# Stacks of attention steps 0 and 12 put together in PSUM by products with shifted identities, instead of by a store to DRAM and a load

## The chip, the cores and the metric

One Trainium2 chip, one core. The metric is the device time of one execution in microseconds (us), the median of several runs. The profile is one further execution, with the hardware profiler on.

## The reference, cut to what matters

Five attention layers over x of shape 4 x 256 x 128 (16 heads of 8), each with a residual and a layer norm, then mixtures of experts. The first layer, causal:

```python
q = (x @ Wq).reshape(b, s, h, hd).transpose(0, 2, 1, 3)   # k, v alike; h = 16, hd = 8
scores = jnp.einsum('bhqd,bhkd->bhqk', q, k)
scores = jnp.where(causal[None, None], scores, -jnp.inf)
attn = jax.nn.softmax(scores / np.sqrt(hd), axis=-1)
ctx = jnp.einsum('bhqk,bhkd->bhqd', attn, v).transpose(0, 2, 1, 3).reshape(b, s, d)
return ctx @ Wo + bo
```

Layers 0 to 2 are followed by a feed-forward part and a mixture of 32 experts; layers 3 (a window of 128, with biases) and 4 by a mixture of 8 experts.

## The kernel before, in words

**Steps.** One step is one batch of one layer: 4 x 5 = 20 steps. `SEGMENTS` holds two pipelines, steps 0 to 11 and 12 to 19, with the first mixture between them. In the loop `for lo, hi in SEGMENTS: for i in range(lo - 2, hi + 1)`, which each engine runs (TensorE line 1137, ScalarE 1362, VectorE 1979, GpSimd 2197, SyncE 614), iteration i does three things side by side in 16 slots j: it projects q, k and v of step i + 2, takes scores and row maxima of step i + 1, and exponentials and values of step i. The order on an engine is the order of the code: nothing overtakes.

**Stacks.** q and k are split into three bf16 parts (high by ScalarE, rest by VectorE, middle by ScalarE, low by GpSimd: `low_part`, line 2098). So that one product of two stacks gives all nine cross terms of a head, a stack holds the parts in rows: `stackQ` has the parts of q three times, `stackK` has each part of k repeated; row 72 is the mask (`MASK_ROW`, ones in Q), rows 73 to 75 are the parts of the row maximum (ones in K). Moving the parts from "dimension of all heads on partitions" to "rows of each head" goes by way of DRAM: `store_parts` (line 553) writes q_parts and k_parts, `load_parts` and `load_stacks` (lines 563, 586) read them back, three copies of Q (192 KB each) and K (576 KB). There are three buffers (n % 3). Steps 0 and 12 load heads 0 to 7 ahead of the rest (`in_halves`, line 436).

**Scores.** `score_chunk` (line 722) takes two heads of 128 queries: two products over 73 rows (line 737), and the causal or window mask by one more product (743). VectorE takes row maxima (1472). After 8 chunks it splits them in parts (1492), TensorE transposes them (`turn_max`, line 849), ScalarE copies them to mT (1251), and SyncE sends them to rows 73 to 75 of stackQ (`send_max`, line 598). `exp_chunk` (line 747) takes the scores the other way round with the maximum within (759, 766); ScalarE applies the exponential (1233); `values_unit` multiplies with v, four heads in four column groups of TensorE (780).

**Constant rows.** `set_q_rows` (VectorE, 1973) and `set_k_rows` (GpSimd, 2068) put ones into rows 64 to 75 of each buffer once per segment or once.

**SyncE's order.** In iteration i: `send_max(i, 1)`, `store_parts(i + 2)`, then `load_parts(i + 2)`, then `send_max(i + 1, 0)`. Only at step 12 does the send stand ahead of the load:

```python
                    if i + 2 < hi:
                        store_parts(i + 2)
                        if i + 1 == SEGMENTS[1][0]:
                            send_max(i + 1, 0)
                        load_parts(i + 2)
                    if lo <= i + 1 < hi and i + 1 != SEGMENTS[1][0]:
                        send_max(i + 1, 0)
```

**Between the segments.** GpSimd gathers the outputs of the experts (2165), VectorE weighs and adds them (`combine`, line 1811), which gives x of step 12 and the following steps.

## Time and profile before

| | |
|---|---|
| median of 3 runs | 734.99 us (733.58 to 739.36) |
| profiled execution | 738.91 us, its span 737.2 us |
| TensorE (PE), matmuls | 596.3 us busy |
| VectorE (DVE) | 497.0 us |
| ScalarE (ACT) | 328.5 us |
| GpSimd (POOL) | 197.5 us |
| moved by DMA | 64.68 MB |

The span runs from the first to the last instruction; the time of the execution has some 1.7 us around it. Busy times overlap. PEld is the loading of stationary operands, SPq the queue of SyncE, which issues DMAs. L737 is line 737 of the kernel.

### The profile page before, as it was taken

To read this page: it belongs to the slowest core of one execution; us is meant where nothing else is said; L and a number is where in the kernel's file an instruction comes from. 1 tells how busy PE (TensorE), PEld (TensorE's weight loads), DVE (VectorE), ACT (ScalarE), POOL (GpSimd) and SP (SyncE) were. 2 spreads that over 40 slices of the span, in tenths; PEclk is the share of its full clock that TensorE was granted. 3 is DMA by queue.
4 is the path that set the end of the run, shared out by engine and by line. 5 is a ranking of instruction groups with operands and counts; after the bars stand their busy time and mean duration, and the time that the engine had idled before them with its cause. 6 is when DMAs were issued, how large, how long until landed. Compare 5 with 4: busy or idle time off the path is not lost.

```text
span 737.2 us, 15137 instructions
## 1 busy us (share of the span) xinstructions
PE 596.3 (81%) x5394; PEld 416.4 (56%) x5394; DVE 497.0 (67%) x1751; ACT 328.5 (45%) x698; POOL 197.5 (27%) x249
## 2 busy tenths in 40 slices
PE   4789999999999876849999035899999986438994
PEld 1556655555555545639999013466655543237993
DVE  3767899998888757773435238777989962674434
ACT  2156656666766642303444013466657664003440
POOL 6111111122221234047650674301111000015402
PEclk9999999999999987678999557899999998556998
DMA  4454554323323270016872144433422221002310
GB/s 108 125 119 126 135 130 102 100 63 75 95 74 77 65 236 3 29 24 150 246 205 47 46 121 110 103 70 84 102 60 73 55 67 36 15 5 60 110 31 28
DMA packets 67020, 64.68 MB, mean 88 GB/s; under 512 B 8105, under 2 KB 61026, under 8 KB 64354
## 3 DMA queue, kind: packets, MB, share of 16 engines
q1 hardware_dynamic: 64018, 57.68, 29.9%
q0 software_dynamic: 2928, 6.04, 3.9%
q8 instruction: 43, 0.70, 0.4%
q14 instruction: 31, 0.25, 0.1%
HBM read 51.14 MB, written 12.06 MB: 86 GB/s over the span
## 4 chain that ended last, share of the span: by engine, by line
PE 47%; DVE 22%; issue 11%; DMA 9%; POOL 5%; ACT 3%; SPq 2%; POOLq 0%; DVEq 0%; ACTq 0%
PE ps L759 5%; DMA stackK<-k_parts_dram 5%; PE ps L780 5%; PE ps L1003 5%; PE ps L737 4%; DVE ps L1468 4%; PE ps L766 3%; PE ps L1017 3%; PE ps L1111 2%; PE ps L1074 2%; POOL arena L2165 2%; PE ps L1085 2%; PE ps L794 2%; DVE mx L1472 2%; DMA stackQ<-mT 2%
## 5 line engine op out<-in xcount | busy, mean ns | idle before, releaser
L1233 ACT ACTIVATE arena<-ps 128x512 f32<-128x512 f32 (+1 forms) x320 | 173.4, 553 | 81.5 <-PE ps L766 69.9
L1472 DVE TENSOR_REDUCE mx<-ps 128x2 f32<-128x256 f32 (+1 forms) x192 | 109.8, 596 | 31.9 <-PE ps L743 25.7
L737 PE MATMUL ps<-stackK,stackQ 73*128 73x256 bf16 (+1 forms) x640 | 119.6, 273 | 13.6 <-DMA stackK<-k_parts_dram 9.8
L759 PE MATMUL ps<-stackQ,stackK 76*128 76x256 bf16 (+1 forms) x640 | 118.9, 268 | 6.1 <-DMA stackQ<-mT 5.9
L1468 DVE CUSTOM_DVE_ANT_0 ps<-ps,given 128x256 f32<-128x256 f32 x256 | 101.0, 451 | 4.6 <-PE ps L737 4.0
L780 PE MATMUL ps<-arena,v_aug 128*32 128x256 f32 (+1 forms) x1280 | 95.5, 372 | 1.9 <-ACT arena L1233 1.1
L737 PEld LDWEIGHTS ps<-stackK,stackQ 73*128 73x128 bf16 x640 | 63.6, 102 | 42.9 <-DMA stackK<-k_parts_dram 11.5
L759 PEld LDWEIGHTS ps<-stackQ,stackK 76*128 76x128 bf16 x640 | 51.2, 100 | 61.0 <-issue 25.7
L2139 POOL TENSOR_TENSOR rstd<-var_eps,neg_half 128x2 f32<-128x2 f32 x36 | 25.3, 703 | 200.7 <-DVE var_eps L1529 200.7
L2150 POOL DMA_INDIRECT slot_rows<-x_dram,tok x40 | 44.1, 1103 | 45.0 <-DVE tok L1740 34.9
L2101 POOL TENSOR_TENSOR q_parts<-q_rest,q_parts 128x256 bf16<-128x256 f32 x20 | 13.4, 669 | 135.7 <-ACT q_parts L1225 135.7
L766 PE MATMUL ps<-givenT,ident_b 128*128 128x512 bf16 x128 | 48.9, 382 | 0.0
L780 PEld LDWEIGHTS ps<-arena,v_aug 128*32 128x32 f32 x1280 | 25.3, 108 | 39.3 <-issue 24.0
L1777 DVE TENSOR_TENSOR hT<-xT_all,ps 128x320 f32<-128x320 f32 x32 | 15.6, 487 | 40.5 <-ACT xT_all L1319 39.6
L743 PE MATMUL ps<-tri,ident_b 128*128 128x256 bf16 (+1 forms) x128 | 42.4, 332 | 0.0
L2165 POOL DMA_INDIRECT arena<-slot_y_dram,slot_from x32 | 32.5, 1014 | 30.5 <-DMA slot_y_dram<-y_rows 21.8
L766 PE MATMUL ps<-tri,ident_b 128*128 128x256 bf16 (+1 forms) x128 | 39.8, 311 | 0.0
L1241 ACT ACTIVATE arena<-ps 128x512 f32<-128x512 f32 x40 | 23.9, 597 | 32.3 <-PE ps L780 32.3
L1468 DVE DVE_READ_ACCUMULATOR2_ANT mx<- 128x1 f32 x256 | 35.6, 139 | 0.0
L694 PE MATMUL ps<-ident,X 128*128 128x128 f32 x32 | 8.2, 349 | 30.8 <-DVE X L1544 24.8
L2186 POOL DMA_INDIRECT slot_rows<-x_dram,g_eq x16 | 18.2, 1138 | 42.0 <-DVE g_eq L1910 38.5
L794 PE MATMUL ps<-ident,arena 128*128 128x128 f32 x160 | 25.6, 285 | 3.2 <-ACT arena L1241 1.6
(301 smaller groups left out, 1105.7 us busy)
## 6 DMA issues: line engine op xcount, KB each, us to landing
stackQ<-q_parts_dram SPq DMA_DIRECT2D x54, 192.0 KB
stackK<-k_parts_dram SPq DMA_DIRECT2D x18, 576.0 KB
q_parts_dram<-q_parts SPq DMA_DIRECT2D x60, 64.0 KB
k_parts_dram<-k_parts SPq DMA_DIRECT2D x20, 192.0 KB, 2.1
slot_y_dram<-y_rows SPq DMA_DIRECT2D x32, 80.0 KB
wg_b<-in_L_ffn_wg SPq DMA_DIRECT2D x8, 256.0 KB, 3.9
wu_b<-in_L_ffn_wu SPq DMA_DIRECT2D x8, 256.0 KB, 4.4
wd_b<-in_L_ffn_wd SPq DMA_DIRECT2D x8, 256.0 KB, 5.3
```

The source lines that it names most:

```text
L737: mm = pe.matmul(psM[:, at % 3, j * S:j * S + kw], stackQ[0:KEY_ROWS, buf, h, qb * P:(qb + 1) * P], stackK[0:KEY_ROWS, buf, h, 0:kw], star ...
L743: mm = pe.matmul(psM[:, at % 3, :].rearrange("p (j k) -> p j k", j=2)[:, :, k0:kw], ident_b[:, :], both(tri_cols[:, 2 * P - (kw - k0):2 * ...
L759: mm = pe.matmul(psE[:, at % 3, i * S + q0:(i + 1) * S], stackK[:, buf, h, kb * P:(kb + 1) * P], stackQ[0:ALL_ROWS, buf, h, q0:S], start=n ...
L766: mm = pe.matmul(psE[:, at % 3, :].rearrange("p (i q) -> p i q", i=2)[:, :, q0:q1], ident_b[:, :], both(mask), start=False, stop=True, ski ...
L780: mm = pe.matmul(psO[32 * j:32 * j + 32, g % 2, q0:S], v_aug[:, n % 3, kb, 4 * g + j, :], probsT[:, at % 3, j, q0:S], start=kb == 0, stop= ...
L794: mm = pe.transpose(psM[:, at % 3, i * P:(i + 1) * P], oT[:, half, gg, qb * P:(qb + 1) * P], ident[:, :])
L1003: mm = pe.matmul(psW[:, e % 2, at + h * CAP:at + (h + 1) * CAP] .rearrange("p (j a) -> p j a", a=ROWS), w[:, j, h * P:(h + 1) * P], rows, ...
L1233: act.activation(probsT[:, unit % 3, i:i + 2, q0:S], psE[:, at % 3, :].rearrange("p (h q) -> p h q", h=2)[:, :, q0:S], ACT.Exp, scale=SCAL ...
L1468: mm = dve.tensor_tensor_reduce(scores, scores, given[:, qb, :], 1.0, FLOOR, ALU.add, ALU.max, mx[:, qb, h + j:h + j + 1])
L1472: mm = dve.tensor_reduce(mx[:, qb, h:h + 2], psM[:, at % 3, :].rearrange("p (h k) -> p h k", h=2)[:, :, 0:kw], AX, ALU.max, negate=True)
L2150: pool.indirect_dma_start(out=slot_tiles[:, g % 3 * CT + j, :], out_offset=None, in_=x_dram, in_offset=bass.IndirectOffsetOnAxis(ap=tok0[: ...
L2165: pool.indirect_dma_start(out=y_chosen[b][:, (t - QB * b) * K0 + k, :], out_offset=None, in_=slot_y_dram, in_offset=bass.IndirectOffsetOnA ...
```

## The change

For steps 0 and 12 (`built(n)`) nothing is stored to DRAM or loaded, but for the mask row. `shifts` is an identity of 128 columns with zeros on both sides (640 columns). Its columns h, h + 16, h + 32, ... as the stationary operand pick the 8 dimensions of head h, and where they start sets in which rows of a block of 32 they land. `build_stacks` does this for two heads at a time into one PSUM bank (banks 3 to 6): per head three parts, each in three column groups (rows 0, 32, 64), 18 products of 256 columns; there are 16 banks, 8 for Q and 8 for K. ScalarE copies each bank into the stack (`put_stacks`). For step 0 four banks are built after its projections, and two more after score chunks 1, 3, 5, 7, 9 and 11; for step 12 ten, and two more after chunks 1, 3 and 5. Built stacks have 100 rows: mask in row 96, maxima in 97 to 99. As they leave parts in rows 72 to 95, VectorE and GpSimd set the constant rows again before the buffer's next load (steps 3 and 15). k and v of a built step are projected into banks of their own without two waits. `combine(0)` works tile by tile. `G` lies in part of `hot`.

```diff
+BLOCK = 32
+BUILT_ROWS = NPART * BLOCK
+STACK_ROWS = BUILT_ROWS + 1 + NPART
...
-        ident_b = sb("ident_b", [P, P], BF16)
+        shifts = sb("shifts", [P, (2 * NPART - 1) * P], BF16)
+        ident_b = shifts[:, (NPART - 1) * P:NPART * P]
...
+        BANKS_BUILT = [(0, 0), (0, 1), (1, 0), (1, 1)] + [(c, p) for p in range(2, 8) for c in range(2)]
+        BUILT_FIRST = {SEGMENTS[0][0]: 4, SEGMENTS[1][0]: 10}
+        BUILD_AFTER = {SEGMENTS[0][0]: (1, 3, 5, 7, 9, 11), SEGMENTS[1][0]: (1, 3, 5)}
+        ROWS_AGAIN = 8
...
+                if built(n - 3):
+                    sp.wait_ge(q_rows_ready, 4 if n < SEGMENTS[1][0] else 8)
+                    sp.wait_ge(k_rows_ready, 4 if n < SEGMENTS[1][0] else 5)
...
                     if i + 2 < hi:
-                        store_parts(i + 2)
-                        if i + 1 == SEGMENTS[1][0]:
+                        if not built(i + 2):
+                            store_parts(i + 2)
+                        if built(i + 1):
                             send_max(i + 1, 0)
                         load_parts(i + 2)
-                    if lo <= i + 1 < hi and i + 1 != SEGMENTS[1][0]:
+                    if lo <= i + 1 < hi and not built(i + 1):
                         send_max(i + 1, 0)
...
+            def build_stacks(n, banks):
+
+                for k in banks:
+                    c, pair = BANKS_BUILT[k]
+                    if c == 0 and k < 2:
+                        pe.wait_ge(q_split, n + 1)
+                    if c == 1 and pair == 0:
+                        pe.wait_ge(k_split, n + 1)
+                    if k >= 4:
+                        pe.wait_ge(stack_put, banks_of(n) + k - 3)
+                    parts = (q_parts, k_parts)[c][:, n % 2, :, :]
+                    for j in range(2):
+                        for part in reversed(range(NPART)):
+                            rows = NPART * DH if part == 0 else BLOCK
+                            at = (NPART - 1 - part) * P + 2 * pair + j
+                            for block in range(NPART):
+                                mm = pe.matmul(psS[BLOCK * block:BLOCK * block + rows, k % 4, j * S:(j + 1) * S],
+                                               shifts[:, at:at + NH * (rows - 1) + 1:NH],
+                                               parts[:, part if c == 0 else block, :], start=part == NPART - 1, stop=part == 0,
+                                               skip_group_check=True)
+                    mm.then_inc(put_together, 1)
...
+                if built(n) and c % 2 == 0:
+                    pe.wait_ge(stack_put, banks_of(n) + BANKS_BUILT.index((1, c // 2)) + 1)
...
                             score_chunk(i + 1, chunk)
+                            if built(i + 1) and chunk in BUILD_AFTER[i + 1]:
+                                build_stacks(i + 1, next_banks(i + 1, chunk))
...
+                    act.wait_ge(put_together, banks_of(n) + k + 1)
+                    act.activation((stackQ, stackK)[c][0:BUILT_ROWS, n % 3, 2 * pair:2 * pair + 2, :],
+                                   psS[:, k % 4, :].rearrange("p (h t) -> p h t", h=2), ACT.Copy).then_inc(stack_put, 1)
...
+                        if built(i - 1) and j == ROWS_AGAIN:
+                            dve.wait_ge(exp_done, 16 * i)
+                            set_q_rows(0)
...
+                    if built(i - 1):
+                        pool.wait_ge(k_split, i + 3)
+                        pool.wait_ge(exp_done, 16 * i)
+                        one_rows(0)
+                        pool.wait_ge(k_rows_ready, 4 if lo == 0 else 5)
```

## Rows read from the trace of the kernel before

**Rows 1.** The page: busy times of the engines, and one group of instructions.

```profile
PE 596.3 (81%) x5394; PEld 416.4 (56%) x5394; DVE 497.0 (67%) x1751; ACT 328.5 (45%) x698; POOL 197.5 (27%) x249
...
L1241 ACT ACTIVATE arena<-ps 128x512 f32<-128x512 f32 x40 | 23.9, 597 | 32.3 <-PE ps L780 32.3
```

**Rows 2.** The chain of waits in order of time: start us, us, what.

```profile
15.66 5.13 DMA stackK<-k_parts_dram
...
27.73 5.41 DMA stackQ<-mT
...
65.39 8.09 DMA stackK<-k_parts_dram
...
434.81 5.80 DMA stackK<-k_parts_dram
```

**Rows 3.** Timeline of TensorE: start us, us, instruction, [idle before, releaser].

```profile
13.74 0.66 PE L694 MATMUL ps<-ident,X 128*128 128x128 f32 x2 [0.61 <-DVE v_aug L1456]
...
19.18 1.22 PE L713 MATMUL ps<-Wv,xT 128*128 128x128 f32 x4 [0.93 <-DVE k_rest L1428]
20.84 0.40 PE L737 MATMUL ps<-stackK,stackQ 73*128 73x128 bf16 x2 [0.44 <-DMA stackK<-k_parts_dram]
21.03 0.42 PE L743 MATMUL ps<-tri,ident_b 128*128 128x256 bf16 x1
...
22.10 0.42 PE L743 MATMUL ps<-tri,ident_b 128*128 128x256 bf16 x1
...
30.19 0.42 PE L743 MATMUL ps<-tri,ident_b 128*128 128x256 bf16 x1
...
33.81 0.42 PE L737 MATMUL ps<-stackK,stackQ 73*128 73x128 bf16 x2
...
39.00 0.27 PE L743 MATMUL ps<-tri,ident_b 128*128 128x256 bf16 x1
```

**Rows 4.** Timeline of SyncE's queue, issue of DMAs.

```profile
24.16 1.12 SPq L591 DMA_DIRECT2D stackQ<-q_parts_dram  x3
...
27.73 8.83 SPq L601 DMA_DIRECT2D stackQ<-mT  x2
...
63.79 1.21 SPq L591 DMA_DIRECT2D stackQ<-q_parts_dram  x3
```

**Rows 5.** Timeline of TensorE: products in column groups and what follows them.

```profile
59.36 0.64 PE L780 MATMUL ps<-arena,v_aug 128*32 128x256 f32 x8
59.94 0.39 PE L759 MATMUL ps<-stackQ,stackK 76*128 76x256 bf16 x2
...
462.59 1.08 PE L780 MATMUL ps<-arena,v_aug 128*32 128x256 f32 x8
463.61 0.61 PE L759 MATMUL ps<-stackQ,stackK 76*128 76x256 bf16 x2
```

**Rows 6.** Timelines of VectorE and GpSimd in the first 14 us.

```profile
7.28 1.76 DVE L1975 MEMSET stackQ<- 12x2048 int32 x1 [0.48 <-issue]
...
10.30 0.67 POOL L2101 TENSOR_TENSOR q_parts<-q_rest,q_parts 128x256 bf16<-128x256 f32 x1 [1.27 <-ACT q_parts L1225]
```

**Rows 7.** Around step 12: GpSimd, stretches (busy us per engine, clock, DMA), VectorE.

```profile
431.48 0.67 POOL L2101 TENSOR_TENSOR k_parts<-k_rest,k_parts 128x256 bf16<-128x256 f32 x1 [1.18 <-ACT k_parts L1225]
...
440.00:445.00 5.00, 4.34 (x21) 3.05 (x22) 2.14 (x4) 0.67 (x2) 2.66 (x3) 0.52 0.45 112
445.00:450.00 5.00, 3.35 (x24) 1.93 (x21) 4.20 (x13) 1.50 (x4) 2.35 (x3) 1.00 0.22 59
...
454.32 2.56 DVE L1819 SCALAR_TENSOR_TENSOR ctx_rows<-arena,gate,ctx_rows 128x128 f32<-128x128 f32 x8
```

**Rows 8.** Timelines where steps 3 and 15 are loaded: VectorE, TensorE, SyncE's queue.

```profile
64.66 1.08 DVE L1472 TENSOR_REDUCE mx<-ps 128x2 f32<-128x256 f32 x2
...
73.52 0.29 PE L737 MATMUL ps<-stackK,stackQ 73*128 73x128 bf16 x2 [0.39 <-DMA stackK<-k_parts_dram]
...
491.41 1.20 SPq L591 DMA_DIRECT2D stackQ<-q_parts_dram  x3
```

More of the change, by code:

```diff
@@ L428, in sends_mask, with mask_row, built, stored_until @@
         def sends_mask(n):
-            return n < 3 or KIND[n // B] == KEYS or KIND[(n - 3) // B] == KEYS
+            return n < 3 or built(n) or built(n - 3) or KIND[n // B] == KEYS or KIND[(n - 3) // B] == KEYS
+        def mask_row(n):
+            return BUILT_ROWS if built(n) else MASK_ROW
         def loads_until(n):
-            return sum(NPART + 1 + (sends_mask(j) and not in_halves(j)) for j in range(n % 3, n + 1, 3))
-        def in_halves(n):
+            return sum((0 if built(j) else NPART + 1) + sends_mask(j) for j in range(n % 3, n + 1, 3))
+        def built(n):
             return n in (SEGMENTS[0][0], SEGMENTS[1][0])
-        def first_half_until(n):
-            return (NPART + 2) * (1 if n == SEGMENTS[0][0] else 2)
+        def stored_until(n):
+            return sum(not built(j) for j in range(n + 1))
+        BANKS_BUILT = [(0, 0), (0, 1), (1, 0), (1, 1)] + [(c, p) for p in range(2, 8) for c in range(2)]
+        BUILT_FIRST = {SEGMENTS[0][0]: 4, SEGMENTS[1][0]: 10}
+        BUILD_AFTER = {SEGMENTS[0][0]: (1, 3, 5, 7, 9, 11), SEGMENTS[1][0]: (1, 3, 5)}
+        ROWS_AGAIN = 8
+        def banks_of(n):
+            return len(BANKS_BUILT) * (0 if n == SEGMENTS[0][0] else 1)
+        def next_banks(n, chunk):
+            k = BUILT_FIRST[n] + 2 * BUILD_AFTER[n].index(chunk)
+            return range(k, k + 2)
         def token_bank(b):
@@ L586, in load_stacks @@
-            def load_stacks(n, heads, loaded):
-                buf, par, rows = n % 3, n % 2, NPART * DH
-                cols = slice(heads.start * S, heads.stop * S)
+                        .then_inc(stack_loaded[buf], 16)
+                if built(n):
+                    return
+                rows = NPART * DH
+                sp.wait_ge(q_stored, 16 * NPART * stored_until(n))
                 for o in range(NPART):
-                    sp.dma_start(stackQ[o * rows:(o + 1) * rows, buf, heads, :],
-                                 q_parts_dram[par, :, :, cols].rearrange("d s n -> (d s) n")).then_inc(loaded, 16)
-                sp.wait_ge(k_stored, 16 * (n + 1))
-                sp.dma_start(stackK[0:NPART * rows, buf, heads, :],
+                    sp.dma_start(stackQ[o * rows:(o + 1) * rows, buf, :, :],
+                                 q_parts_dram[par].rearrange("d s n -> (d s) n")).then_inc(stack_loaded[buf], 16)
@@ L1155, in _ @@
                             project_v(i + 2)
+                            if built(i + 2):
+                                build_stacks(i + 2, range(BUILT_FIRST[i + 2]))
                         ff = ff_batch(i, lo)
@@ L1187, in _ @@
                             score_chunk(i + 1, chunk)
+                            if built(i + 1) and chunk in BUILD_AFTER[i + 1]:
+                                build_stacks(i + 1, next_banks(i + 1, chunk))
                             chunk += 1
@@ L1214, in high_part @@
                 act.wait_ge(done, n + 1)
-                if n >= 2:
-                    act.wait_ge(stored, per_step * (n - 1))
+                if n >= 2 and stored_until(n - 2) > 0:
+                    act.wait_ge(stored, per_step * stored_until(n - 2))
                 if n // B == 0:
@@ L1225, in middle_part, with put_stacks @@
                 act.activation(parts[:, n % 2, 1, :], restof[:, n % 2, :], ACT.Copy).then_inc(ready, 1)
+            def put_stacks(n, banks):
+                for k in banks:
+                    c, pair = BANKS_BUILT[k]
+                    if c == 0:
+                        act.wait_ge(q_rows_ready, 1 if n < B else 5)
+                    elif n < B:
+                        act.wait_ge(k_rows_ready, 1)
+                    act.wait_ge(put_together, banks_of(n) + k + 1)
+                    act.activation((stackQ, stackK)[c][0:BUILT_ROWS, n % 3, 2 * pair:2 * pair + 2, :],
+                                   psS[:, k % 4, :].rearrange("p (h t) -> p h t", h=2), ACT.Copy).then_inc(stack_put, 1)
             def exp_chunk(n, j):
@@ L1402, in _ @@
                             copy_max(i + 1, 0)
+                        if j == stage_slot(PROJ_V, i) and early and built(i + 2):
+                            put_stacks(i + 2, range(BUILT_FIRST[i + 2]))
+                        if mid and built(i + 1):
+                            for _ in range(scores_in_slot(i, j)):
+                                if chunk in BUILD_AFTER[i + 1]:
+                                    put_stacks(i + 1, next_banks(i + 1, chunk))
+                                chunk += 1
                         if late and j >= 0:
@@ L1993, in _ @@
                             else:
-                                rest(n, k_hi, k_parts, k_rest, psA, bqk[:, n // B, 1:2], k_resid, k_split)
+                                rest(n, k_hi, k_parts, k_rest, psK if built(n) else psA, bqk[:, n // B, 1:2], k_resid, k_split)
                         if j == stage_slot(PROJ_V, i) and early:
```

84 lines of the change are left out of this document (43 added, 41 removed).

## The prediction

> **What bounds the kernel now.** I read the page first: TensorE is busy 81% of the span, VectorE 67%, ScalarE 45% [rows 1]. That is an average over attention steps and two mixtures, so what counts is which wait ends last in the two stretches that the change touches. For that I read the chain of waits in order of time. In the first 80 us its long pieces are transfers of the stacks and maxima [rows 2]: the K stack of step 0 from DRAM (5.13 us), the first half of step 0's maxima (5.41), later the K stack of step 3 (8.09); in the second segment the K stack of step 12 (5.80). Attention starts as a latency chain. Then I read TensorE's timeline. At the start it prepares step 1 from 13.74 to 20.40 us, underneath the transfer of step 0's stacks; step 0's scores run from 20.84 to 30.6, and the first scores of step 1 come at 33.81 [rows 3]. Last, SyncE's queue: step 1's Q copies are issued from 24.16, **before** step 0's maxima at 27.73 [rows 4].
>
> The rows also show TensorE's clock. The same product of 256 columns (line 743) takes 0.42 us up to 30 us and 0.27 us at 39.00 [rows 3]; the score products show the same step. So the whole start runs at the 1.2 GHz level, although the scores from 20.84 on follow each other closely. In the second segment the scores start as the K stack lands, near 440.6 [rows 2], and the granted clock is 0.52 over 440:445 and 1.00 over 445:450 [rows 7]: about 4 us after the dense stretch begins.
>
> **What the change costs and gives, part by part.**
>
> *One bank of a stack* is 18 bf16 products of 256 columns (2 heads, 3 parts, 3 column groups) and one copy of 96x512 by ScalarE. No row shows it. Nearest is line 780: four products of 32 stationary columns side by side in column groups, 256 columns, f32, eight records. The next instruction starts 1.02 us later at the low clock, 0.58 at the high one [rows 5]. Four passes of 256 columns make 0.85 and 0.43 us, so the groups do run side by side, and about 0.15 us is left for two rounds of weights. A bank has six rounds: 6 x 0.213 = 1.28 us if the weights are hidden, 6 x (0.213 + 0.075) = 1.73 if not; at the high clock 0.64 to 1.09. I take 1.5 and 0.88, the middle. If the groups didn't overlap it would be 18 x 0.213 = 3.84 us. The copy is a 128x512 form of 0.60 us [rows 1]: below the products, so ScalarE does not pace it.
>
> The Trainium skill, in "TensorE: Matmul & The Clock Gate", Part 3, gives three column tiles of 32 a measured speedup of 2.38 over one after another. By it a bank would be an estimated 18 x 0.213 / 2.38 = 1.61 us, and the time below about 1.5 us longer (14 banks).
>
> *Step 0 up to its first score.* Removed: the store, the load and 5.13 us of landing. The projections of k and v have banks of their own now and drop two waits, so k's split is no later than before. Added: four banks on TensorE. The first can start at 11.05, once GpSimd has split q [rows 6], and the four end at 11.05 + 4 x 1.5 = 17.05. But the preparation of step 1 (13.74 to 20.40, with the wait for its first projection some 6.5 us of ping-pong between four engines) stands behind them in TensorE's order, no longer under a transfer. So scores start at 17.05 + 6.5 = 23.5, not 20.84: the removed wait had work beneath it, and the net is 2.7 us later.
>
> *Step 0's scores.* Two more banks follow chunks 1, 3, 5, 7, 9 and 11. The transposition of the maxima (slot 9) stands behind ten chunks and ten of these banks. At the low clock a pair of chunks is 22.10 - 21.03 = 1.07 us [rows 3]: 5 x 1.07 + 10 x 1.5 = 20.4, so it comes at 43.9, and the maxima are ready (call it t_s) 0.8 us later, at 44.7. If the clock rises after 4 us of dense work, at 27.6, it is 23.5 + 4.1 + 4 x (0.54 + 1.76) + 0.8 = 37.6. If it rises at about 38.7, as here, 42.4. Before, t_s was 27.73.
>
> *The move in SyncE's queue.* In the loop of line 614, `send_max(0, 0)` now stands ahead of `load_parts(1)`. It waits for t_s, and the five DMAs of step 1's load (mask, three Q copies, K) wait behind it. Who needs them: step 1's first scores, TensorE's second item in slot 0 of step 0. A load takes 9.7 us from its first Q issue to the product that waits for it (63.79 [rows 4] to 73.52 [rows 8]). With 0.78 for the send and 0.57 for the mask the scores of step 1 start at t_s + 11.05 instead of 33.81: a delay of t_s - 22.8. That is 14.8, 19.6 or 21.9 us for the three clocks; I take 17, between the first two. From below, 1.28 us per bank at the low clock (four end at 16.2, scores at 22.7) and 0.64 at the high one from there give t_s = 22.7 + 2.7 + 6.4 + 0.7 = 32.5: 9.7 us. From above, 1.73 per bank at the low clock adds 14 x 0.23 = 3.2 to 21.9: 25.
>
> *Steps 3 and 15 reuse the built buffer.* A built K stack leaves parts in rows 72 to 95, so VectorE and GpSimd set rows 64 to 99 to ones again, and `load_parts(3)` waits for both, as does `load_parts(15)`. The memset of 12x2048 takes VectorE 1.76 us [rows 6]; the new one has the same columns in more partitions, and I take the same. It stands in VectorE's order behind slot 8 of step 1, whose row maximum ends at about 65.7 [rows 8], so it ends at 67.5; GpSimd, free after k's split, is done sooner. SyncE issued the first Q copy at 63.79 and now can at 67.5 + 0.57 for the mask, which step 3 now sends: 4.2 us later. TensorE already idled 0.39 us for that load [rows 8], so nothing covers it: about 3.9 us. In step 13, `load_parts(15)` at 491.41 [rows 8] goes to about 495.6; with 9.7 us it landed about as step 14 began, so about 3.8 us. From below either is 0, if VectorE reaches its memset earlier than I place it.
>
> *Step 12.* The split of k ends behind GpSimd's gathers at 432.15 [rows 7]. The first combine, now tile by tile, does its first four operations before the second tile is in; after the cost of links made one by one that gives some 0.6 us back. Ten banks from about 429.7 (split of q): three at 1.5 and, the clock having risen after 4 to 5 us, seven at 0.88 end at 440.5; scores began at 440.6. Six more banks among the scores cost 5.3 us; about 2 come back because the scores now run at the high clock, and TensorE has some 3 us of gaps there. VectorE then reaches the third combine at about 454.8 instead of 454.32 [rows 7], and the next transposition of x hangs on it. I take +0.5; below -1.5, above +5 with slow banks. Send-then-load was the order there already.
>
> The longer contraction (97 and 100 rows for 73 and 76) costs nothing: two score products of 73 rows and 128 columns take 0.40 us, one of 128 rows and 256 columns 0.42 [rows 3]. The wider memset of constants on GpSimd ends before the weights are in.
>
> **Sum.** 17 + 3.9 + 3.8 + 0.5 = 25.2 us on the span of 737.2. The profiled execution took 738.9, the median of the three runs is 735.0; against the median: 760. Bounds: 9.7 + 0 + 0 - 1.5 = +8 (743) and 25 + 4.2 + 4.2 + 5 = +38 (773).
>
> **Rivals.**
> 1. *Start late, refill hidden*: VectorE's memset falls before k's split is stored, or later slack takes it. For it: VectorE is idle a third of the time. Against: step 3 waits already. 17 + 0.5: 752.
> 2. *Slow banks*: stationary columns 16 apart slow the weights, or the groups overlap less. For it: no row has such a stride. Against: line 780. With 3 us per bank at the low clock t_s comes 14 x 1.5 = 21 us later: 781.
> 3. *Hardly a change*: dense identity products bring the high clock at once at 11 us. Four banks end at 13.6, preparation takes 5, t_s = 18.6 + 2.7 + 6.4 + 0.7 = 28.4, a delay of 5.6; with the refill hidden and a load of 6.5 us on empty queues, +2: 737.
> 4. *Faster*: the dense start carries the high clock through steps 0 and 1, and the banks hide among them. It decides only from t_s under 22.8, since step 1's load stands behind it. With t_s at 19, -3.8; 2.5 from step 0's exponentials at the high clock, 1.5 at step 12, the refill hidden: 727. Against: ten chunks and 14 banks lie ahead of t_s.
> 5. *ScalarE paces the banks*: 0.60 us per bank where products take less. t_s = 23.5 + 2.7 + 10 x 0.6 + 0.8 = 33.0, a delay of 10.2, and with the refills 753. It needs banks under 0.60 us on TensorE; mine take 0.88 to 1.5. The Trainium skill, "TensorEngine Tiling (Array Packing)", section "PSUM Bottleneck", says that after a fourfold speedup the copy may be what limits.
>
> **Chances.** Forecast (start and at least one refill, 748 to 770) 0.60; rival 1 0.12; rival 2 0.08; rival 3 0.07; rival 4 0.08; rival 5 0.05. A measurement of this kernel tells about 1% (7 us) from none. Faster: rival 4, 0.08. Within 1%: rival 3, 0.07. Slower: the rest, 0.85. The range 737 to 775 takes in both bounds and rival 3, and leaves out rivals 2 and 4. All but these two are on one side; the likeliest case's own range is 748 to 770.
>
> **What would show it.** The profile after should show bank products of step 0 from about 11 us, 1.3 to 1.7 us a bank; scores of step 0 from 23 to 24; the first send of maxima at 37 to 45, and behind it the Q copies of step 1; the first scores of step 1 about 11 us after that send, with TensorE waiting for the K stack; memsets of 1.8 us in steps 1 and 13, and waits of 3 to 4 us for the stacks of steps 3 and 15; step 12's scores at about 440 plus the shift. I am wrong if that send comes before 30 us, if step 1's load is issued before it, or if a bank takes under 0.6 us.

## The result, and the profile after

The changed kernel takes 761.4 us (median of four runs, 758.1 to 766.9); the kernel before took 734.6 beside it. The ratio is 1.037, with a 95% interval of 1.032 to 1.041: slower. The profiled execution spans 765.2 us, against 737.2 before. The forecast was 760, in a range of 737 to 775, and on the span 25.2 us more; it became 28.0 more (26.9 between the medians). Ratios are taken from the fast runs; a profile is of one execution, and e8's is a slow one (737.4 us, where the median is 730.1). The kernel after's profile is of the longest of its four runs (766.9), and e7's of the shortest of its ten (731.1, median 736.6). So a profile's stages say more than its span. The total is close, but terms of the sum missed in opposite directions, and that is what the rest is about.

The page of the kernel after, its row of busy times, which answers to [rows 1]; the engines' shares are the same within a point:

```profile
PE 620.9 (81%) x5970; PEld 438.1 (57%) x5970; DVE 503.9 (66%) x1753; ACT 347.4 (45%) x730; POOL 202.4 (26%) x251
```

**The start.** TensorE's timeline of the kernel after (start us, us, instruction, [idle before, releaser]); it answers to [rows 3]. Line 761 is the bank products, 36 of them are two banks; 784 is the score product, 715 the transposition of x:

```profile
11.25 2.79 PE L761 MATMUL ps<-q_parts,shifts 128*32 128x256 bf16 x36 [1.01 <-POOL q_parts L2181]
13.83 2.35 PE L761 MATMUL ps<-k_parts,shifts 128*32 128x256 bf16 x36
16.11 0.44 PE L715 MATMUL ps<-ident,X 128*128 128x128 f32 x2
17.20 0.70 PE L722 MATMUL ps<-xT,Wq 128*128 128x256 f32 x2 [0.66 <-ACT xT L1257]
18.84 1.08 PE L730 MATMUL ps<-xT,Wk 128*128 128x256 f32 x2 [0.93 <-DVE q_rest L1499]
...
21.87 0.42 PE L784 MATMUL ps<-stackK,stackQ 97*128 97x128 bf16 x2
...
23.07 1.50 PE L761 MATMUL ps<-q_parts,shifts 128*32 128x256 bf16 x18
24.36 1.49 PE L761 MATMUL ps<-k_parts,shifts 128*32 128x256 bf16 x18
...
35.06 0.88 PE L761 MATMUL ps<-q_parts,shifts 128*32 128x256 bf16 x18
35.77 0.82 PE L761 MATMUL ps<-k_parts,shifts 128*32 128x256 bf16 x18
...
45.24 0.40 PE L784 MATMUL ps<-stackK,stackQ 73*128 73x128 bf16 x2 [6.82 <-DMA stackK<-k_parts_dram]
...
47.77 0.63 PE L715 MATMUL ps<-ident,X 128*128 128x128 f32 x2
```

SyncE's queue of the kernel after, issues of DMAs (answers to [rows 4]):

```profile
35.35 0.82 SPq L621 DMA_DIRECT2D stackQ<-mT  x1
...
36.89 1.35 SPq L611 DMA_DIRECT2D stackQ<-q_parts_dram  x3
```

Read by starts: a bank takes 24.36 - 23.07 = 1.29 us at the low clock and 35.77 - 35.06 = 0.71 at the high one. The stretches of this kernel (busy us per engine, granted clock, DMA share, GB/s) say where the levels lie:

```profile
15.00:20.00 5.00, 3.33 (x30) 1.64 (x24) 0.42 (x1) 2.30 (x6) 0.78 (x2) 0.90 0.03 8
20.00:25.00 5.00, 4.15 (x37) 3.12 (x40) 1.97 (x4) 1.07 (x3) 3.40 (x5) 0.50 0.28 74
25.00:30.00 5.00, 5.00 (x98) 3.73 (x90) 2.04 (x4) 2.48 (x5) 0.00 (x0) 0.92 0.00 0
```

0.50 is the level of 1.2 GHz. (Ahead of 15 us the record says 1.00 while the first banks take 1.29 us, the duration of the low level; there I go by the durations.) Step 1's Q copies are issued behind the maxima, at 36.89 where it was 24.16, and TensorE then stands for 6.82 us. The transposition of x of step 2 comes at 47.77, where the kernel before has it at 36.37: 11.4 us lost.

**Step 3's load.** Timelines of VectorE, GpSimd, SyncE's queue and TensorE of the kernel after (answers to [rows 8]):

```profile
75.48 1.56 DVE L1572 CAST m_parts<-mx 128x16 bf16<-128x16 f32 x1
77.07 0.17 DVE L1573 TENSOR_TENSOR m_rest<-mx,m_parts 128x16 f32<-128x16 f32 x1
...
79.41 1.76 DVE L2047 MEMSET stackQ<- 36x2048 int32 x1 [0.48 <-issue]
...
75.20 1.80 POOL L2146 MEMSET stackK<- 36x2048 int32 x1
...
81.24 0.56 SPq L603 DMA_DIRECT2D stackK<-key_mask_dram  x1
81.84 1.35 SPq L611 DMA_DIRECT2D stackQ<-q_parts_dram  x3
...
84.13 0.77 SPq L621 DMA_DIRECT2D stackQ<-mT  x1
...
90.90 0.61 PE L806 MATMUL ps<-stackQ,stackK 76*128 76x256 bf16 x2 [4.03 <-DMA stackQ<-mT]
91.51 0.42 PE L784 MATMUL ps<-stackK,stackQ 73*128 73x128 bf16 x2
...
94.07 0.64 PE L715 MATMUL ps<-ident,X 128*128 128x128 f32 x2
```

Two things stand here that the prediction did not have. While GpSimd's memset runs (75.20 to 77.00), VectorE's cast of 16 columns takes 1.56 us, where the next operation of the same size takes 0.17. And what TensorE waits for in the end is not the K stack of step 3 but step 2's maxima, sent right behind the load (84.13) and there only at 90.90. The first scores of step 3 follow at 91.51, 9.67 us behind the first Q issue, where the kernel before had 9.73: the maxima came about when the stack did.

**Step 12.** Timelines of TensorE and VectorE of the kernel after (answers to [rows 7]):

```profile
450.81 2.79 PE L761 MATMUL ps<-q_parts,shifts 128*32 128x256 bf16 x36 [1.01 <-POOL q_parts L2181]
...
455.94 0.82 PE L761 MATMUL ps<-q_parts,shifts 128*32 128x256 bf16 x18
456.60 0.82 PE L761 MATMUL ps<-k_parts,shifts 128*32 128x256 bf16 x18
...
459.97 0.29 PE L784 MATMUL ps<-stackK,stackQ 97*128 97x128 bf16 x2
...
475.96 2.56 DVE L1891 SCALAR_TENSOR_TENSOR ctx_rows<-arena,gate,ctx_rows 128x128 f32<-128x128 f32 x8
```

**Where the 28 us are.** The transposition of x of each step marks a place on all kernels. I compare its distances, since the long mixture between steps 11 and 12, in which nothing was changed, differs by up to 7 us from profile to profile (207.3 us in e7, 214.4 in e8, 212.9 in the kernel before). All numbers are us, from TensorE's timelines; the ratio is to the kernel before.

| kernel | x of step 2 at | steps 3 to 5 | 12 to 14 | 15 to 17 | span | ratio (95%) |
|---|---|---|---|---|---|---|
| before | 36.37 | 37.72 | 34.78 | 37.29 | 737.2 | 1 |
| after | 47.77 | 46.21 | 35.90 | 45.36 | 765.2 | 1.037 (1.032 to 1.041) |
| e1 load first | 39.34 | 46.58 | 35.99 | 45.59 | 760.8 | 1.033 (1.023 to 1.043) |
| e2 VectorE's rows in slot 0 | 46.10 | 39.17 | 35.89 | 39.19 | 745.9 | 1.018 (1.010 to 1.026) |
| e5 only VectorE's memset | 45.63 | 43.89 | 33.45 | 41.88 | 750.8 | 1.025 (1.015 to 1.036) |
| e3 refill by early zeros | 46.66 | 36.88 | 35.52 | 36.74 | 747.7 | 1.013 (1.004 to 1.022) |
| e4 e1 and e3 | 38.60 | 35.75 | 35.82 | 37.01 | 737.9 | 1.008 (1.005 to 1.011) |
| e6 VectorE's work moved | 38.67 | 37.06 | 36.03 | 36.74 | 739.9 | 1.006 (1.003 to 1.008) |
| e7 woven | 36.69 | 36.97 | 33.48 | 36.74 | 729.3 | 1.001 (0.998 to 1.004) |
| e9 only step 12 | 36.86 | 37.66 | 36.02 | 36.74 | 737.8 | 1.002 (0.999 to 1.005) |
| e8 thin banks | 33.29 | 37.73 | 31.83 | 36.74 | 735.6 | 0.991 (0.988 to 0.995) |
| e10 only step 0, woven | 37.08 | 36.70 | 34.55 | 36.74 | 732.3 | 0.997 (0.994 to 1.001) |

For the kernel after: 11.4 at the start, 8.5 from step 3 to 5, 1.1 from 12 to 14, 8.1 from 15 to 17, together 29.1; 1.1 come back elsewhere (1.0 more between steps 2 and 3, 1.7 less between steps 17 and 19, 0.5 less between steps 5 and 11).

### The profile page after: what moved, and what is told of

Same layout as the page of the kernel before. It is cut to its first block, busy times and chain, and to the rows that moved or that the text cites. A ratio compares the mean times of both kernels' runs of the same rounds, so it can differ in the third digit from the quotient of the medians.

```text
span 765.2 us, 16343 instructions
## 1 busy us (share of the span) xinstructions
PE 620.9 (81%) x5970; PEld 438.1 (57%) x5970; DVE 503.9 (66%) x1753; ACT 347.4 (45%) x730; POOL 202.4 (26%) x251
## 4 chain that ended last, share of the span: by engine, by line
PE 50%; DVE 22%; issue 11%; DMA 7%; POOL 5%; ACT 3%; SPq 1%; POOLq 0%; DVEq 0%; ACTq 0%
PE ps L806 6%; PE ps L827 5%; PE ps L1050 5%; PE ps L784 4%; DVE ps L1539 3%; PE ps L813 3%; PE ps L1064 3%; PE ps L761 3%; DMA stackQ<-mT 3%; PE ps L1158 2%; PE ps L1121 2%; DMA stackK<-k_parts_dram 2%; PE ps L841 2%; POOL arena L2245 2%; PE ps L1132 2%
## 5 line engine op out<-in xcount | busy, mean ns | idle before, releaser
L806 PE MATMUL ps<-stackQ,stackK 76*128 76x256 bf16 (+3 forms) x640 | 120.7, 272 | 11.3 <-DMA stackQ<-mT 11.3
L784 PE MATMUL ps<-stackK,stackQ 73*128 73x256 bf16 (+3 forms) x640 | 116.7, 268 | 13.1 <-DMA stackK<-k_parts_dram 8.6
L806 PEld LDWEIGHTS ps<-stackQ,stackK 76*128 76x128 bf16 (+1 forms) x640 | 51.6, 100 | 66.5 <-issue 25.8
L784 PEld LDWEIGHTS ps<-stackK,stackQ 73*128 73x128 bf16 (+1 forms) x640 | 62.2, 101 | 42.2 <-DMA stackK<-k_parts_dram 9.4
L813 PE MATMUL ps<-givenT,shifts 128*128 128x512 bf16 x128 | 48.7, 380 | 0.0
L790 PE MATMUL ps<-tri,shifts 128*128 128x256 bf16 (+1 forms) x128 | 41.0, 321 | 0.0
L813 PE MATMUL ps<-tri,shifts 128*128 128x256 bf16 (+1 forms) x128 | 40.9, 320 | 0.0
L2245 POOL DMA_INDIRECT arena<-slot_y_dram,slot_from x32 | 32.5, 1014 | 31.7 <-DMA slot_y_dram<-y_rows 23.0
```

Source lines behind the costliest of these rows:

```text
L784: mm = pe.matmul(psM[:, at % 3, j * S:j * S + kw], stackQ[0:mask_row(n) + 1, buf, h, qb * P:(qb + 1) * P], stackK[0:mask_row(n) + 1, buf, ...
L790: mm = pe.matmul(psM[:, at % 3, :].rearrange("p (j k) -> p j k", j=2)[:, :, k0:kw], ident_b[:, :], both(tri_cols[:, 2 * P - (kw - k0):2 * ...
L806: mm = pe.matmul(psE[:, at % 3, i * S + q0:(i + 1) * S], stackK[0:mask_row(n) + 1 + NPART, buf, h, kb * P:(kb + 1) * P], stackQ[0:mask_row ...
L813: mm = pe.matmul(psE[:, at % 3, :].rearrange("p (i q) -> p i q", i=2)[:, :, q0:q1], ident_b[:, :], both(mask), start=False, stop=True, ski ...
L2245: pool.indirect_dma_start(out=y_chosen[b][:, (t - QB * b) * K0 + k, :], out_offset=None, in_=slot_y_dram, in_offset=bass.IndirectOffsetOnA ...
```

## The experiments

My theory after the result: three separate places. The start costs because step 1's load waits behind maxima that now come late; the two refills cost because of where the memsets stand; step 12 costs about a microsecond. The rivals: that the products themselves, or the copies, set the start whatever the queue does; and that the refills are only the shadow of a late start.

### e1: step 1's load ahead of step 0's maxima

```diff
-                        if built(i + 1):
+                        if i + 1 == SEGMENTS[1][0]:
                             send_max(i + 1, 0)
                         load_parts(i + 2)
-                    if lo <= i + 1 < hi and not built(i + 1):
+                    if lo <= i + 1 < hi and i + 1 != SEGMENTS[1][0]:
                         send_max(i + 1, 0)
```

> The changed kernel with one edit: step 1's stack load stands ahead of step 0's maxima in SyncE's queue again. Theory A (the order in the queue costs it): in the changed kernel step 1's scores start at 45.24 us, 9.9 us after the maxima are ready at 35.35; with the edit the load is issued from about 22.5, right after step 1's store, and the scores of step 1 start when TensorE gets there, at about 38.2: 7 us less, 754 for 761. Theory B (the banks on TensorE alone cost it, the load would be late anyway): the maxima then queue behind the load as in the kernel before, and the time changes by less than 2 us.

Measured: ratio 1.033 (the kernel after has 1.037, and the intervals overlap), median 762.0 where 754 was expected. So the runs show no gain in the whole; what the order does is read from the stages. SyncE's queue of this kernel:

```profile
23.02 1.35 SPq L611 DMA_DIRECT2D stackQ<-q_parts_dram  x3
...
34.05 5.90 SPq L621 DMA_DIRECT2D stackQ<-mT  x2
```

The load is issued 13.9 us sooner and the transposition of step 2 comes 8.4 sooner (39.34). But only 4.6 of it are left at step 4 (89.49 against 94.07), and what is left at the end is not clear of the noise. The timelines of TensorE and VectorE of this kernel show the next thing in line:

```profile
41.54 0.41 PE L784 MATMUL ps<-stackK,stackQ 73*128 73x256 bf16 x2 [1.57 <-DVE mx L1543]
...
38.93 1.76 DVE L2047 MEMSET stackQ<- 36x2048 int32 x1 [0.48 <-issue]
40.72 0.43 DVE L2108 TENSOR_SCALAR given<-given_i 128x512 bf16<-128x512 int32 x1
41.07 1.94 DVE L1543 TENSOR_REDUCE mx<-ps 128x2 f32<-128x256 f32 x4
```

VectorE fills buffer 2's constant rows and makes the mask of the given keys while step 1's first row maxima wait. As the kernel was changed, both lay under the 6.82 us of transfer. So the order in the queue is most of the start's loss up to step 2, but 3.3 of the 8.4 us are lost again between steps 2 and 3 (23.44 us, 20.16 in the kernel after).

### e2, e3 and e5: whose memset costs the refill

e2 moves VectorE's memset from slot 8 to slot 0 and leaves GpSimd's:

```diff
-        ROWS_AGAIN = 8
+        ROWS_AGAIN = 0
```

> The changed kernel with VectorE's memset of the constant rows in slot 0 of steps 1 and 13 instead of slot 8. Theory A (the load of steps 3 and 15 waits for the place of that memset in VectorE's order): GpSimd's memset, which ends at 77.0 us in the changed kernel, becomes the gate, the load starts about 4 us sooner, and so in step 13: 8 us less in all, 753. Theory B (the loss comes from GpSimd's memset and VectorE running at once, the cast of 16 columns taking 1.56 us): the load starts sooner but the cast stays slow; under 3 us less.

e3 keeps the mask of buffer 0 in row 96 and its maxima in rows 97 to 99 from step 0 on, so that steps 3, 6 and 9 need no ones put back. The rows between need only be zero on one side, and GpSimd does that at the head of the iteration:

```diff
         def mask_row(n):
-            return BUILT_ROWS if built(n) else MASK_ROW
+            return BUILT_ROWS if n % 3 == 0 else MASK_ROW
...
-                        if built(i - 1) and j == ROWS_AGAIN:
-                            dve.wait_ge(exp_done, 16 * i)
-                            set_q_rows(0)
...
                 for i in range(lo - 2, hi + 1):
+                    if built(i - 1):
+                        pool.wait_ge(e_full, 16 * i)
+                        zero_rows(0)
```

> The changed kernel, but the reused buffer keeps its mask in row 96 and its maxima in rows 97 to 99 in all steps that use it; then only K's rows 72 to 95 have to be zero, and GpSimd alone sets them, at the head of its iteration (steps 1 and 13), where it is idle. The outputs stay the reference's. Theory A (refilling for steps 3 and 15 costs 6.6 and 7.0 us between the transpositions of x before and after): both go, 13 to 15 us less, 747. Theory B (those steps are late for another reason, as the clock): under 4 us less.

e5 has the same rows, but VectorE zeroes rows 64 to 95 of Q in slot 8, and GpSimd does nothing:

```diff
                         if built(i - 1) and j == ROWS_AGAIN:
                             dve.wait_ge(exp_done, 16 * i)
-                            set_q_rows(0)
+                            dve.memset(stackQ[64:BUILT_ROWS, 0, :, :].rearrange("p h t -> p (h t)").bitcast(I32), 0)\
+                                .then_inc(q_rows_ready, 1)
...
-                    if built(i - 1):
-                        one_rows(0)
```

> As the kernel that zeroes K's rows, but it is Q's rows that are zeroed, by VectorE, in slot 8 as in the changed kernel, and GpSimd sets nothing. The outputs stay the reference's. It parts the refill in two: what VectorE's place costs stays, what GpSimd's memset beside VectorE costs goes. If the slow cast (1.56 us for 0.17) is due to GpSimd's memset, the casts take 0.17 to 0.3 us and the time falls by about 3 us (1.4 in each of two steps), to 758; if not, the cast stays slow and the time is the changed kernel's.

Measured, steps 3 to 5: 46.21 as changed, 43.89 with VectorE's memset alone (e5), 39.17 with it early (e2), 36.88 with neither in the way (e3). The four make a square: VectorE's place is worth 46.21 - 39.17 = 7.0, or 43.89 - 36.88 = 7.0; GpSimd's memset, with the mask copy that e3 and e5 spare, 2.3 either way. (In e2 the first Q copy leaves 3.8 us sooner behind step 3's transposition than in the kernel after; the 7.0 hold what followed from the late load too, the wait for the maxima and the low clock. That is why e2 gave 12.8 us between medians where 8 were expected.) Steps 15 to 17 give 6.2 or 5.1, and 3.5 or 2.5. Without the refill the stretch is back at 37, as before. So the refill is no shadow of the late start: in e3 the start is still late (46.66).

VectorE's timelines around the parts of the maxima. In e5, without GpSimd's memset, the cast is short:

```profile
73.89 0.18 DVE L1571 CAST m_parts<-mx 128x16 bf16<-128x16 f32 x1
...
76.50 1.76 DVE L2100 MEMSET stackQ<- 32x2048 int32 x1 [0.48 <-issue]
```

In e3, with GpSimd's memset earlier, another cast is the long one (timelines of VectorE and GpSimd):

```profile
61.67 1.42 DVE L1571 CAST m_parts<-mx 128x16 bf16<-128x16 f32 x1
...
61.26 1.80 POOL L2147 MEMSET stackK<- 32x2048 int32 x1 [6.31 <-PE ps L812]
```

The long cast goes wherever GpSimd's memset goes; in e3 it costs nothing that the stretch shows. And in e2 the load has a head start on the maxima (SyncE's queue, then TensorE, of e2):

```profile
76.48 1.35 SPq L611 DMA_DIRECT2D stackQ<-q_parts_dram  x3
...
81.34 0.77 SPq L621 DMA_DIRECT2D stackQ<-mT  x1
...
85.54 0.39 PE L806 MATMUL ps<-stackQ,stackK 76*128 76x256 bf16 x2 [0.81 <-DMA stackQ<-mT]
```

With 4.9 us between the first Q copy and the maxima, TensorE waits 0.81 us for them; with 2.3 us between them, in the kernel after, 4.03; with 2.2 in e5, 2.60 (its mask copy is not there). The first product behind the stall takes 0.61 us in the kernel after and 0.39 in e2: behind the long stall the low clock is back.

### e4, e6 and e7: the places together, and the banks woven in

e4 is e1 and e3 in one kernel.

> The changed kernel with both edits measured so far: step 1's load ahead of step 0's maxima in SP's queue, and the refill by zeros (buffer 0 keeps the mask in row 96 and the maxima in 97 to 99 through the first half, GpSimd alone zeroes rows 64 to 95 of K at the head of the iteration, VectorE writes nothing). Theory: the start and the two refills are separate places, so the gains add. The order of the load alone moved the transposition of x of step 4 by -4.6 us, the refill by zeros moved the end from 765.2 to 747.7; so a span of 747.7 - 4.6 = 743, a ratio of 1.008 to the kernel before. Rival: TensorE's clock or a queue takes one of them back, as half of the start's gain was taken back: a span of 747 or more. If the refills are really undone, the distance from x of step 3 to x of step 5 is 37 us (before 37.7).

Measured: 1.008, span 737.9 for the 743 expected. At the stages the gains add, and none is taken back: step 4 comes at 78.20, 7.8 sooner than in e3 (86.04). Between steps 2 and 3 e4 too loses 1.6 us against e3, but 1.4 come back before step 4; in e1, where the refill follows, nothing came back.

e6 also takes VectorE's two operations out of the way of step 1's row maxima:

```diff
-                    if i < 0:
+                    if i < -1:
                         set_q_rows(i + 3)
...
+                        if i == -1 and j == 1:
+                            set_q_rows(2)
+                        if i == -1 and j == 4:
+                            dve.wait_ge(mask_loaded, 32)
+                            dve.tensor_scalar(given[:, :, :], given_i[:, :, :], 0.0, MASKED, ALU.is_equal, ALU.mult)\
+                                .then_inc(given_made, 1)
```

> e4 with two operations of VectorE moved: the memset of buffer 2's rows of Q and the comparison that makes the mask of the given keys go from the end of the first iteration of the preparation, where they stood ahead of step 1's row maxima once the load came earlier, to slots 1 and 4 of the iteration before. Theory: they were what took back 3 of the 8 us, so the stall at the start of step 1's scores (1.57 us on VectorE, and 3 us of low clock behind it) goes: a span 1.5 to 3 us under e4's, about 741. Rival: the part taken back was the next transfer (stack 2 waits for DMA at 58 us in any case): no difference to e4.

Measured: 1.006 (1.003 to 1.008) against e4's 1.008 (1.005 to 1.011). The stall is gone from the timeline and step 3 comes 1.9 us sooner (59.01 for 60.90), but step 4 only 0.5. The intervals overlap. The rival forecast the outcome, but not by the right cause. The next wait is for step 1's maxima; TensorE's timelines of e4 and then of e6:

```profile
57.81 0.39 PE L805 MATMUL ps<-stackQ,stackK 76*128 76x256 bf16 x2 [1.62 <-DMA stackQ<-mT]
...
55.27 0.61 PE L805 MATMUL ps<-stackQ,stackK 76*128 76x256 bf16 x2 [2.13 <-DMA stackQ<-mT]
```

What e6 waits for is there 2.5 us sooner, so the transfer was not a fixed limit. But behind this one wait of 2.13 us TensorE is at the low level until about 61.5 (0.61 us for the product, and 0.63 for step 3's transposition where e4 has 0.41); e4 waits 1.62 us here and 1.09 at 59.41, 2.7 in all for e6's 2.5 (2.13 and 0.37), and stays at the high level. Of the 2.5 us, 1.9 are left at step 3 and 0.5 at step 4; in between e6 is at the low level and e4 isn't.

e7 puts banks 2 to 5 of step 0 between the transposition and the projections of step 1, and turns the first maxima one slot sooner:

```diff
                             turn_x(i + 2)
+                            if i == -1:
+                                build_stacks(0, range(2, 3))
...
                             project_q(i + 2)
+                            if i == -1:
+                                build_stacks(0, range(3, 4))
...
-        BUILD_AFTER = {SEGMENTS[0][0]: (1, 3, 5, 7, 9, 11), SEGMENTS[1][0]: (1, 3, 5)}
+        BUILD_AFTER = {SEGMENTS[0][0]: (3, 5, 7, 9, 11), SEGMENTS[1][0]: (1, 3, 5)}
...
-            return 9 if i < lo else TURN_MAX[0]
+            return 8 if i == -1 else 9 if i < lo else TURN_MAX[0]
```

> e6 with banks 2 to 5 of step 0 put between the transposition and the projections of step 1, where TensorE waits for ScalarE and VectorE, and not into one block ahead of step 0's scores and between them; maxima of step 0 turned one slot sooner. Theory: TensorE's products for the stacks and their copies set the start, so four banks of 0.7 to 1.3 us that lie in waiting time bring the maxima 2 to 4 us sooner, and the span to 738 to 740, level with the kernel before (737.2). Rival: ScalarE's copies between the parts of step 1's projections delay q and k of step 1, whose stores the load of step 1 waits for; then the transposition of x of step 2 stays where e6 has it and the span does too.

Measured: 1.001 (0.998 to 1.004), level with the kernel before. TensorE's timeline of e7 at the start, and SyncE's queue:

```profile
11.27 2.64 PE L761 MATMUL ps<-q_parts,shifts 128*32 128x256 bf16 x36 [0.68 <-POOL q_parts L2199]
13.84 0.44 PE L715 MATMUL ps<-ident,X 128*128 128x128 f32 x2
14.21 0.88 PE L761 MATMUL ps<-k_parts,shifts 128*32 128x256 bf16 x18
...
16.65 0.70 PE L730 MATMUL ps<-xT,Wk 128*128 128x256 f32 x2
17.28 0.88 PE L761 MATMUL ps<-q_parts,shifts 128*32 128x256 bf16 x18
...
19.77 0.28 PE L784 MATMUL ps<-stackK,stackQ 97*128 97x128 bf16 x2
...
20.58 1.36 SPq L611 DMA_DIRECT2D stackQ<-q_parts_dram  x3
...
29.07 8.23 SPq L621 DMA_DIRECT2D stackQ<-mT  x2
```

The banks lie where TensorE had waited for ScalarE and VectorE. TensorE's pauses are filled, and it stays at the high level: the projection of k takes 0.70 us here and 1.08 in the kernel after, and no bank from 14.21 on takes 1.29. The maxima leave at 29.07 instead of 35.35, and step 2 comes at 36.69. That is 2.0 us before e6, whose maxima leave at 33.38. The weaving and the earlier turn of the maxima were changed together, and no run parts them.

### e8: thinner banks

e8 is e4 with 6 products in a bank instead of 18; the rows of two of the three parts stay empty, so the scores of steps 0 and 12 are not those of the reference. (By the edit it is the third, lowest part of q that stays, not the high one as the expectation has it. The number and shape of the products are the same either way.)

```diff
-                        for part in reversed(range(NPART)):
-                            rows = NPART * DH if part == 0 else BLOCK
+                        for part in (2,):
+                            rows = BLOCK
```

> e4 (738 us of span) with each bank put together from the high parts alone: 6 products in place of 18, so that the other two parts of each number are left out of the scores of steps 0 and 12; copies, waits and order as in e4. Theory: in the start TensorE is busy without a gap from 21 to 35 us, so the products set when step 0's maxima are ready: ten banks among the scores at 0.71 would shrink to some 0.3, the maxima of step 0 (34.0 before) come 4 us sooner and x of step 2 lies at 34 to 35 instead of 38.6; the rest stays or the low clock comes back because TensorE has gaps. Rival: the copies by ScalarE (0.59 us each, two behind every second chunk) or VectorE's row maxima set the pace, and x of step 2 stays within 1 us of 38.6.

Measured: 0.991, median 730.1. In its profile step 2 comes at 33.29, 5.3 us before e4. So the products set the start once the queue doesn't, and the copies stand just behind them. TensorE's timeline of e8:

```profile
30.10 0.28 PE L783 MATMUL ps<-stackK,stackQ 97*128 97x128 bf16 x2 [0.36 <-ACT stackK L1287]
...
51.26 0.61 PE L805 MATMUL ps<-stackQ,stackK 76*128 76x256 bf16 x2 [1.94 <-DMA stackQ<-mT]
```

It also hints at a ceiling of the idea at the start. Step 2 is 3.1 us ahead of the kernel before, step 3 0.3 ahead (55.16 against 55.50), step 4 0.3 (74.68 against 75.01): the lead is spent in waits for what comes by DMA, 1.94 us for the maxima of step 1 above all, and the kernel before has the same wait in the same place (1.72 us, at 53.43). Its profile shows 3.0 us of gain between steps 12 and 14, and only 1.6 in the whole span; where the rest of the gain (6.2 us between medians) lies, the profile can't say.

### e9 and e10: one stack at a time

e9 has step 12 alone put together, and step 0 by way of DRAM in halves. e10 has e7's step 0, and step 12 by way of DRAM in halves. The core of e9 (in e10 the two steps change places):

```diff
         def built(n):
-            return n in (SEGMENTS[0][0], SEGMENTS[1][0])
+            return n == SEGMENTS[1][0]
+
+        def in_halves(n):
+            return n == 0
```

> Step 0's stacks by way of DRAM in two halves as in the kernel before, step 12's alone put together by products, with the refill by zeros behind step 12. Theory: the start costs 11.4 us because the maxima that hold up the load come later, and the refill of step 3 belongs to it; step 12 by itself costs the path about 1 us, since the load that it spares had been hidden and the products take its place. So x of steps 2 to 12 lies where the kernel before has it, x of step 14 is 1 us later at most, and the span is 737 to 739: same. Rival: step 12's form costs more than the trace showed (row maxima held up by the products among its scores, the mask and the maxima in new rows): 741 or more.

> e7 (ratio 1.0007 to the kernel before) with step 12's stacks by way of DRAM in two halves, as the kernel before has them; step 0's woven as in e7. Theory: step 12 by products costs the 1 us that e9 showed (ratio 1.0024) and step 0 woven costs nothing, so this is 1 us under e7: a ratio of 0.998 to 1.000, from x of step 12 to x of step 14 34.8 us as in the kernel before (35.8 to 36.0 in e4, e6 and e9). Rival: what e9 lost came from its start (its x of step 3 was 2 us later) and not from step 12; then this is e7's time or above.

Measured: e9 1.002 (0.999 to 1.005); e10 0.997 (0.994 to 1.001). Neither can be told from the kernel before; e10 is the fastest arrangement here that computes everything, and still no gain that this measurement can show. Between steps 12 and 14 e9 takes 36.02 and e10 34.55, with 34.78 before: by this row step 12 by products costs 1.2 us. But e5 and e7, built too, take 33.45 and 33.48. The first products there tell them apart: two banks in 1.54 us in e7, in 2.79 in the kernel after. TensorE's timeline of e7:

```profile
424.13 1.54 PE L761 MATMUL ps<-q_parts,shifts 128*32 128x256 bf16 x36 [1.01 <-POOL q_parts L2199]
```

With the clock up from the first bank the change gains 1.3 us there, with the clock up from the fifth it loses 1.2. Why it is up sooner in two of the nine kernels that put step 12 together with whole banks isn't settled: the products are the same, and from step 12's transposition to the first bank TensorE does the same things in 5.16 to 5.17 us in the kernel after, e4, e5 and e7. With one profile of each kernel, this may be a matter of the execution and not of the kernel; then these rows don't price step 12 either way. e9's start is 2.6 us behind that of the kernel before at step 4 (77.65), behind a longer wait for DMA at 55.21 with the same transfers; I can't say more of it than that transfers vary.

## Why the prediction was right, and where it was wrong

**Right: the mechanism of the start.** The removed wait had the preparation of step 1 beneath it; four banks stand ahead of it; the scores of step 0 come later than before (21.87 against 20.84); `send_max(0, 0)` holds up step 1's load; nobody gains from the transfer that is gone. e1 shows that the order in the queue is the larger part up to step 2: 8.4 of 11.4 us (8.1 between e3 and e4).

**Wrong in size: the start, 17 us, measured 11.4.** The step that failed is the time of a bank and the time at which the clock rises, which together set t_s. I took the middle, 1.5 and 0.88 us; it was the lower bound each time, 1.29 and 0.71 (0.65 in a row at step 12). The rounds of weights are hidden completely. Scores started at 21.87 instead of 23.5, since the banks took 16.11 - 11.25 = 4.9 us for 6.0 and the preparation behind them 5.8 for 6.5. The clock was up from 25.8 us, where my earliest case had 27.6. The maxima were sent at 35.35, below all three cases (37.6, 42.4, 44.7) and above my bound of 32.5. The load behind them took 9.9 us to the first scores of step 1, against 11.05: from the first Q issue 8.35 us, not 9.7. That the bound was right and the middle wrong is a lesson of its own: line 780 has two rounds of weights in eight records of f32, and its 0.15 us of overhead was not a price per round.

**Right: the groups overlap.** 18 products of 256 columns at the high level are 18 x 0.107 = 1.92 us one after another; 0.65 measured is 2.95 times less, nearly three. The 2.38 that the Trainium skill gives in "TensorE: Matmul & The Clock Gate", Part 3, would have made an estimated 0.81; here the measurement decides. Rival 2 (slow banks) is out. Rival 5 (ScalarE paces the banks) is out by 0.06 to 0.12 us: the copy of 96x512 takes 0.59 and a bank 0.65 to 0.71. In e8, with banks under that, TensorE waits for the copy (0.36 us at 30.10). The Trainium skill, "TensorEngine Tiling (Array Packing)", section "PSUM Bottleneck", says that this may happen; e8 agrees.

**Wrong in size: the refills, 3.9 and 3.8, measured 8.5 and 8.1.** The step that failed is the end of VectorE's memset ("so it ends at 67.5"), and that the load's delay was taken as the whole cost. GpSimd was done sooner, as forecast (77.0, VectorE 81.2). First, set against step 3's transposition, the first Q copy came at 81.84 - 67.93 = 13.9 us where it had come at 63.79 - 55.50 = 8.3, so 5.6 late instead of 4.2. Of the 1.4 more, 0.8 came with the cast that GpSimd's memset stretched (VectorE's memset starts 11.5 us behind that transposition, and 10.7 in e5), and 0.5 is the pause ahead of a memset, which [rows 6] shows and the working left out. I had asked only when GpSimd would be done, not what it does to VectorE meanwhile. Second, I moved the load and forgot the maxima behind it in the queue: they landed 6.72 us after their issue, with 1152 KB of stack (three copies of 192 and one of 576) ahead of them, and TensorE stood 4.03 us, with the exponentials of step 2 held up too. Third, behind the stall the clock is low. Together these two cost 2.9 us: 1.0 between the first Q issue and step 4 (12.2 us, 11.2 before) and 1.9 from step 4 to 5 (20.07 us, 18.21 before); 5.6, 1.0 and 1.9 make the 8.5. No run parts the held-up work from the clock.

**Right within a microsecond: step 12,** +0.5 forecast, +1.1 measured, by a path that differs in detail: four banks at 1.3 and six at 0.65 end at 459.9, 9.1 us after the first, against 10.7 in my working. That both numbers are near is in part luck: e5 and e7, with the same banks, are 1.3 us faster than the kernel before at this place.

**Right: the two refills both cost.** Rival 1 (refill hidden, 752) fell: the two stretches cost 16.6 us. Rival 3 (hardly a change) needed the high clock at 11 us and a hidden refill. The clock did rise near 15, but only for the banks; it fell again in the pauses of the preparation. Rival 4 (faster) decided from t_s under 22.8, and t_s was 35.35. e7 comes to rival 3's time by another way: another order in the queue, the refill out of the way, and work in the pauses, with which the clock stays up.

So the total came out right because +5.6 us too much at the start stood against 4.6 and 4.3 us too little at the refills. The forecast of the sign and the places holds; the closeness of 760 to 761.4 is in part luck.

## What to carry to other kernels

A transfer that is removed gives nothing where another engine's work lay beneath it, and it can cost where an in-order queue is then led by a wait that comes later: before a send is put ahead of a load, compare the times at which each gets ready. When a load moves, move what is queued behind it too: small transfers right behind a big one land with it. Products added for data movement are nearly free only where TensorE pauses; woven into the pauses they cost nothing here that the runs can show, and the clock stayed high; as one block in front they cost the block, and the clock fell in the pauses behind it.

## What the runs showed of the hardware that I had not expected

- A memset of 36x2048 int32 by GpSimd (32x2048 in e3; 1.80 us) held a VectorE cast of 128x16 to its end: 1.56, 1.42 and 1.49 us (at 75.48 in the kernel after, at 61.67 in e3, at 512.83 in the kernel after) for 0.17. With the memset gone (e5) it is 0.18. In VectorE's busy time this looks like work.
- Three column groups of 32 ran as one, with weights hidden: 0.65 us for 18 products of 256 columns, at the low level 1.29, 2.0 times as long.
- TensorE's level changed four times in the first 50 us of the kernel after: up near 15 within dense banks, down by 18.84 after 1.6 us of idle time in two pieces, up at 25.8, and down again at 45.24 (a product pair of 73x128 takes 0.40) after 6.82 us of idle time.
- Nine kernels with the same banks of step 12 fell into two groups there, 33.5 and 35.5 to 36.0 us from step 12 to 14, by whether the first banks found the high level. e4 kept the high level over waits of 1.62 and 1.09 us, e6 lost it behind one of 2.13. Profiles of one execution each should be compared stage by stage.
